# Splitting the intra-chunk matmuls of a linear-attention kernel by head parity, and joining two evictions

**Profiler page.** How to read it: one execution, slowest core, us unless ns; L and a number is a source line. 1 busy time by engine, 2 the same in 40 slices (tenths; PEclk the granted TensorE clock), 3 DMA queues, 4 the chain that set the end, 5 groups by cost and what they waited for, 6 DMA issues and landing times.

```text
span 2193.1 us, 26366 instructions; the slowest of 8 cores (2161.0 to 2193.1 us)
## 1 busy us (share of the span) xinstructions
PE 1808.1 (82%) x9392; PEld 848.3 (39%) x9556; DVE 407.3 (19%) x803; ACT 403.1 (18%) x679; POOL 285.4 (13%) x263
## 2 busy tenths in 40 slices
PE   0777888898787788999868777899977878899986
PEld 0343443343234344444324344444433434444432
DVE  0212121111121212221111121222021121211111
ACT  0131221111013222111002213211011222211101
POOL 2032242110003121000001203000010212100001
PEclk9976879999987787999989687999998888799998
DMA  9129099975620001222541000222453010032264
GB/s 175 17 19 117 1 108 139 156 135 133 180 71 7 32 1 59 87 76 82 174 137 39 20 20 11 87 77 78 115 173 115 1 44 1 15 87 78 73 184 156
DMA packets 127936, 180.01 MB, mean 82 GB/s; under 512 B 58800, under 2 KB 58816, under 8 KB 127424
## 3 DMA queue, kind: packets, MB, share of 16 engines
q1 hardware_dynamic: 73728, 151.03, 23.6%
q0 software_dynamic: 54080, 27.28, 11.8%
HBM read 188.76 MB, written 35.65 MB: 102 GB/s over the span
## 4 chain that ended last, share of the span: by engine, by line
PE 72%; DMA 11%; DVE 6%; issue 5%; ACT 3%; POOL 3%; DVEq 0%; SPq 0%; ACTq 0%; POOLq 0%
PE pF L721 14%; PE pF L729 14%; PE pF L410 11%; PE pF L809 10%; PE pF L587 8%; DMA wdr<-wd_scr 5%; PE pF L469 5%; PE pF L385 2%; DMA wo_bf<-woT 2%; PE pF L512 2%; DMA wgr<-wg_scr 2%; ACT v_tm L477 2%; DVE h1f L633 1%; PE pF L546 1%; PE pF L535 1%
## 5 line engine op out<-in xcount | busy, mean ns | idle before, releaser
L809 PE MATMUL pF<-wdr,h_fm 128*128 128x512 bf16 x1444 | 347.8, 395 | 56.7 <-DMA wdr<-wd_scr 54.6
L721 PE MATMUL pF<-x_fm,wgr 128*128 128x512 bf16 x1508 | 362.8, 381 | 16.2 <-DMA wgr<-wg_scr 10.9
L729 PE MATMUL pF<-x_fm,wur 128*128 128x512 bf16 x1500 | 360.0, 379 | 4.0 <-DMA wur<-wu_scr 2.1
L410 PE MATMUL pF<-x_fm,wqkv_bf 128*128 128x512 bf16 x1000 | 235.5, 397 | 17.0 <-DVE x_fm L395 10.0
L809 PEld LDWEIGHTS pF<-wdr,h_fm 128*128 128x128 bf16 x1472 | 143.6, 101 | 260.1 <-issue 115.5
L743 DVE TENSOR_TENSOR h_fm<-silu_s,pF 128x512 bf16<-128x512 bf16 x192 | 132.0, 688 | 539.6 <-PE pF L729 539.6
L721 PEld LDWEIGHTS pF<-x_fm,wgr 128*128 128x128 bf16 x1536 | 150.1, 98 | 197.4 <-issue 20.4
L729 PEld LDWEIGHTS pF<-x_fm,wur 128*128 128x128 bf16 x1536 | 150.2, 98 | 184.8 <-issue 5.1
L740 ACT ACTIVATE silu_s<-pF 128x512 bf16<-128x512 f32 x192 | 114.6, 597 | 557.5 <-PE pF L721 557.4
L587 PE MATMUL pF<-wo_bf,y_fm 128*128 128x512 bf16 x480 | 174.0, 542 | 9.8 <-issue 9.8
L680 ACT ACTIVATE sqs<-h1f 128x1024 bf16<-128x1024 f32 x64 | 67.3, 1051 | 562.7 <-DVE h1f L828 387.7
(11 more groups left out here) (80 smaller groups left out, 1002.7 us busy)
## 6 DMA issues: line engine op xcount, KB each, us to landing
wdr<-wd_scr SPq DMA_DIRECT2D x256, 256.0 KB, 3.1
wgr<-wg_scr SPq DMA_DIRECT2D x96, 256.0 KB, 2.7
wur<-wu_scr SPq DMA_DIRECT2D x96, 256.0 KB, 2.7
x_tm<-x SPq DMA_DIRECT2D x32, 512.0 KB, 4.4
out<-out_sb SPq DMA_DIRECT2D x32, 512.0 KB, 3.5
wqkv_bf<-wqkvT POOLq DMA_DIRECT2D x8, 768.0 KB, 24.5
wg_scr<-wgT POOLq DMA_DIRECT2D x24, 256.0 KB, 12.8
wu_scr<-wuT POOLq DMA_DIRECT2D x24, 256.0 KB, 13.5
```

What stands on the lines that cost most here:

```text
L410: last = e.matmul(pF[:, b, :], wqkv_bf[:, kc, oc * P:(oc + 1) * P], x_fm[:, kc, :], start=(kc == 0), stop=(kc == DC - 1))
L721: last = e.matmul(pF[:, b, :], wgr[:, slot, kc, :], x1_fm[:, kc, t2 * 512:(t2 + 1) * 512], start=(kc == 0), stop=(kc == DC - 1))
L729: last = e.matmul(pF[:, b, :], wur[:, slot, kc, :], x1_fm[:, kc, t2 * 512:(t2 + 1) * 512], start=(kc == 0), stop=(kc == DC - 1))
L809: last = e.matmul(pF[:, 1 + 2 * j + n2, :], h_fm[:, hc, gc * P:(gc + 1) * P], wdr[:, slot, n2 * 512:(n2 + 1) * 512], start=False, stop=(id ...
```

**Timings so far.**

- times of two runs: 2192.64 and 2402.91 us
- the profiled execution's own time: 2194.61 us
- its span: 2193.1 us
- spans of the 8 cores: 2161.0 to 2193.1 us
- granted TensorE clock, mean of each core: 0.893 to 0.910
- busy: TensorE matmul: 1808.1 us (82%)
- busy: TensorE weight load: 848.3 us (39%)
- busy: VectorE: 407.3 us (19%)
- busy: ScalarE: 403.1 us (18%)
- busy: GpSimd: 285.4 us (13%)

**Task.**

```python
qkv = x @ Wqkv_w.T + Wqkv_b            # q, k, v: (B, 16, L, 64)
k = k * scale
scores = jnp.einsum('bhld,bhmd->bhlm', q, k)
causal = jnp.tril(jnp.ones((L, L), dtype=scores.dtype))
y = jnp.einsum('bhlm,bhmd->bhld', scores * causal, v)
x = _layernorm(x + (y @ out_w.T + out_b))
h = _silu(x @ wg.T) * (x @ wu.T)       # wg, wu, wd: int32 weights * 1/127
x = _layernorm(x + h @ wd.T)
```

**Patch.** The 16 intra matmuls become two operations of eight, first the even heads, then (after the state update) the odd heads. Each waits for its own half of `at_sb` only: `r_at` is replaced by `r_at_e` and `r_at_o`. The 16 cross matmuls become an operation of their own. The two activations that evict banks 5 and 6 become one over 1024 elements.

```diff
-        def y_mm_f(c, g):
-            def y_mm(e):
+        def y_intra_f(c, g, par):
+            def y_intra(e):
                 last = None
-                for h in range(HEADS):
+                for h in range(par, HEADS, 2):
                     pair = h // 2
                     r0 = 64 * (h % 2)
                     last = e.matmul(
...
-                if g > 0:
-                    for h in range(HEADS):
...
+        def y_cross_f(c):
+            def y_cross(e):
+                last = None
+                for h in range(HEADS):
...
                 pl.op("dve", lambda e: e.tensor_tensor(
                     at_sb[:, 0:4, :], pF[:, 1, :], mask4[:], ALU.mult),
-                    reads=[rb[1], r_consts], writes=[r_at] + rh_at)
+                    reads=[rb[1], r_consts], writes=[r_at_e] + rh_at)
...
                 pl.op("pool", lambda e: e.tensor_tensor(
                     at_sb[:, 12:16, :], at_sb[:, 12:16, :], mask4[:],
                     ALU.mult),
-                    reads=[r_consts], writes=[r_at] + rh_at)
+                    reads=[r_consts], writes=[r_at_o] + rh_at)
...
                 pl.op("pe", y_zero_f(), reads=[r_consts],
                       writes=[rb[5], rb[6]])
+                pl.op("pe", y_intra_f(c, g, 0),
+                      reads=[r_v[c], r_at_e, r_consts],
+                      writes=[rb[5], rb[6]])
                 if g < 15:
                     pl.op("pe", s_upd_f(c, g), reads=[r_k[c], r_v[c]],
                           writes=[rb[0]])
-                reads = [r_v[c], r_at, r_consts] + (
-                    [r_Ssb] + r_qk[0:8] if g > 0 else [])
-                pl.op("pe", y_mm_f(c, g), reads=reads,
+                pl.op("pe", y_intra_f(c, g, 1),
+                      reads=[r_v[c], r_at_o, r_consts],
                       writes=[rb[5], rb[6]])
+                if g > 0:
+                    pl.op("pe", y_cross_f(c),
+                          reads=[r_Ssb, r_consts] + r_qk[0:8],
+                          writes=[rb[5], rb[6]])
 
                 def y_ev(e):
-                    e.activation(y_fm[:, 0:4, :], pF[:, 5, :], AF.Copy)
-                    return e.activation(y_fm[:, 4:8, :], pF[:, 6, :],
-                                        AF.Copy)
+                    return e.activation(
+                        y_fm[:].rearrange("p a n -> p (a n)"),
+                        pF[:, 5:7, :].rearrange("p a n -> p (a n)"), AF.Copy)
```

More of the change, by code:

```diff
@@ L213, in build_core_program @@
     r_at = Res()
+    r_at_e, r_at_o = Res(), Res()
     r_y = Res()
@@ L541, in y_mm @@
                         skip_group_check=True)
-                if g > 0:
-                    for h in range(HEADS):
[L544 to L552, removed]
-                return last
-            return y_mm
+                return last
+            return y_intra
+        def y_cross_f(c):
+            def y_cross(e):
+                last = None
+                for h in range(HEADS):
+                    pair = h // 2
+                    r0 = 64 * (h % 2)
+                    last = e.matmul(
+                        pF[r0:r0 + 64, 5 + pair // 4,
+                           (pair % 4) * P:(pair % 4 + 1) * P],
+                        S_sb[r0:r0 + 64, pair * 64:(pair + 1) * 64],
+                        qk_fm[r0:r0 + 64, pair, c * P:(c + 1) * P],
+                        start=False, stop=True,
+                        skip_group_check=True)
+                return last
+            return y_cross
         def s_upd_f(c, g):
@@ L605, in a_tile_rest @@
                     at_sb[:, 0:4, :], pF[:, 1, :], mask4[:], ALU.mult),
-                    reads=[rb[1], r_consts], writes=[r_at] + rh_at)
+                    reads=[rb[1], r_consts], writes=[r_at_e] + rh_at)
                 pl.op("act", lambda e: e.activation(
                     at_sb[:, 4:8, :], pF[:, 2, :], AF.Copy),
-                    reads=[rb[2]], writes=[r_at] + rh_at)
+                    reads=[rb[2]], writes=[r_at_e] + rh_at)
                 pl.op("pool", lambda e: e.tensor_tensor(
                     at_sb[:, 4:8, :], at_sb[:, 4:8, :], mask4[:], ALU.mult),
-                    reads=[r_consts], writes=[r_at] + rh_at)
+                    reads=[r_consts], writes=[r_at_e] + rh_at)
                 pl.op("pe", at_par_f(c, 1), reads=list(r_qk),
@@ L616, in a_tile_rest @@
                     at_sb[:, 8:12, :], pF[:, 3, :], mask4[:], ALU.mult),
-                    reads=[rb[3], r_consts], writes=[r_at] + rh_at)
+                    reads=[rb[3], r_consts], writes=[r_at_o] + rh_at)
                 pl.op("act", lambda e: e.activation(
                     at_sb[:, 12:16, :], pF[:, 4, :], AF.Copy),
-                    reads=[rb[4]], writes=[r_at] + rh_at)
+                    reads=[rb[4]], writes=[r_at_o] + rh_at)
                 pl.op("pool", lambda e: e.tensor_tensor(
```

**Effect.** The edit hardly moved the run time (-0.47%).

The change makes the kernel slightly faster: 2186.16 us against 2197.08 us (medians over 42 and 41 runs), and the ratio of the undisturbed runs is 0.9953 with a 95% interval of [0.9934, 0.9971]. Both medians include some executions in which a die ran slower; the ratio leaves them out. The forecast of 2213 us, above the kernel before, was wrong in sign and outside its range.

A forecast was written before the change was run, and what follows sets the result against it. The prediction took TensorE to set the time in the chunk loop. It summed about +21 us from the order of heads, 0 in chunk 0 and -1 from the eviction: 2193 + 20 = 2213 us, range 2194 to 2230.

The forecast's parts named there:

- grouping the heads costs TensorE time: Intra matmuls, all 32 chunks: eight in a row to one half of the output partitions no longer run two at a time; +28.6 us.
- the pace of the row of score matmuls: Score matmuls, already grouped by parity: 512 took 58.1 us against 29.5 us for 512 alternating intra matmuls.
- what the split saves: Chunk 0: eight even-head matmuls go into the wait for masked scores, which gets no shorter; 0.5 us times 8, 4 us.
- the eviction is worth next to nothing: Banks 5 and 6: one eviction for two saves perhaps 0.1 us in 8 places where TensorE waits; 1 us.
- +21 from the order of heads: The 24 chunks after chunk 0 of each tile: grouping is in full on the path, 24/32 of 28.6 us.
- 0 in chunk 0: The 8 first chunks: the odd half alone takes 0.96 us, as much as all sixteen before, eating up the 4 us saved.
- -1 from the eviction: The sum's term for one eviction of banks 5 and 6 in place of two: 1 us saved.
- the forecast's premise: Chunk loop, from chunk 1 of each tile: TensorE's matmuls follow without a gap; it waits for masked scores only in chunk 0.
- The forecast's strongest rival: Intra matmuls: grouping costs nothing, the 64-row operand slows the score matmuls; 4 + 1 us saved, 2188 us; no separate chance given.

**Why the prediction was wrong.**

**The main cause.** TensorE's clock, which the forecast left at its old level. In the chunk loops (the eight passes over a 512-token tile, together 437.4 us of a core's time before and 424.9 after) it goes between 2.4 and 1.2 GHz: where it was followed, it fell behind idle time of TensorE and came back behind dense work. The kernel before spent 270.0 us of its loops at 1.2 GHz, the changed one 217.9 us. What TensorE does in 52 us at 1.2 GHz takes it half as long at 2.4 GHz, which is 26 us won (an estimate, as if it were busy throughout). The matmuls that the change does not touch show about the same sum: output projection -21.4 us, scores -3.4, output bias -3.2, cross matmuls -1.0, together -29.0 us. It is not a matter of two profiles: the granted clock of whole runs was 0.906 to 0.913 in all 31 runs of the changed kernel that the ratio is formed from, and 0.899 to 0.904 in 28 of the kernel before. With the grouped order of heads as the only edit, the time was 0.9955 of before [0.992, 0.9989], that of the whole change (0.9953).

**Its direction is that of TensorE's work.** With the old order and 64 useless 128x512 matmuls added to the chunks, the kernel was faster as well, 0.9965 [0.994, 0.9991], and its projection fell from 173.3 to 150.6 us. With 14.7 us more idle time in TensorE's waits instead, it was slower, 1.0043 [1.0017, 1.007]. With useless transposes inside TensorE's existing waits for VectorE it took 0.9857 [0.9815, 0.99] of the time. The Trainium skill, on the page "TensorE: Matmul & The Clock Gate", section "What's actually happening", says that "the default state is throttled, and activity releases the throttle"; these runs agree, with 192.4 us at 1.2 GHz in the loops with the useless matmuls against 270.0 us without.

**Right: grouping the heads costs TensorE time; too large: the size.** Forecast were 28.6 us over all chunks and 21 us on the path, at the pace of the row of score matmuls. With the order alone changed, the 16 intra matmuls of a chunk take 1.40 us in place of 0.99 at 1.2 GHz and 0.80 in place of 0.55 at 2.4 GHz (medians), and in the loops they grew by 12.1 us (25.8 to 37.9). In the whole change intra matmuls and state update together grew by 20.4 us, of which 7.7 us lie in what were waits of chunk 0: 12.7 us on the path. Within one half of the output partitions the forecast had the pace right: at 1.2 GHz grouped intra matmuls start 107 ns apart, like the score matmuls. But the row of the scores holds more than that, since the program drains TensorE between their two groups and the second starts 0.42 us behind the last of the first; and where the two intra groups meet, odd heads start beside the last even ones, 5 to 8 ns apart. The same page, section "The mechanism" under "Packing small matmuls", says that small matmuls in different tiles of the array overlap; the trace agrees as far as that alternating halves took 0.57 us for 16 where grouped ones took 0.80, both at 2.4 GHz.

**Right: what the split saves.** The forecast said that the last mask would end no earlier and that the even half would hide in chunk 0's wait. The chain of the changed kernel in chunk 0 shows it (start, duration):

```profile
1843.18 1.16 POOL at_sb L616
...
1845.96 1.16 POOL at_sb L627
1847.12 0.14 issue
1847.26 1.03 PE pF L536 x8
```

VectorE, ScalarE and GpSimd still follow one another, and eight matmuls are left behind the last mask. The waits there fell by 7.7 us (34.5 to 28.5 for the scores, 1.7 to 0 for the copy of S), and the work grew by 8.3 us more than with the order alone (20.4 against 12.1). Without the split, the order alone gave the same time (0.9955 of before against 0.9953), so split and early start are worth nothing beyond the error of these runs.

**Right: the eviction is worth next to nothing.** Alone it gave 0.9982 [0.9954, 1.0009]; with the whole change TensorE's wait for it fell by 1.7 us between the two traces.

**The step that failed** is the sum of terms "+21 from the order of heads, 0 in chunk 0, -1 from the eviction: 2193 + 20". It has no term for the clock, which brought -29.0 us in the untouched matmuls, and its +21 was 12 to 13 us. Per core the loops' balance was: -29.0 untouched matmuls (clock), +20.4 order and split, -7.7 waits of chunk 0, -1.7 eviction, +5.3 wait for VectorE's read, +0.2 the rest: -12.5 us (the ratio makes it about -10 us for the whole kernel). Behind the missing term stands the forecast's premise that from chunk 1 on the matmuls follow one another without a gap: TensorE waits in every one of these chunks for VectorE to read banks 5 and 6, 24 times and 39.4 us in all before. Behind such a gap the clock fell from 1.00 to 0.50 where it was followed, and with these gaps filled it was higher (0.922 over whole runs, against 0.902). The forecast's strongest rival had grouping free of cost (2188 us): near in time by luck, wrong in its reason, since grouping does cost. The profile had the warning in it: the output projection's matmuls of 512 columns took 542 ns each in the kernel before, where those of the same shape in the projection of v took 379 ns.

**Open.** How much of the gain is due to work as such, and how much to the moments at which the idle time comes, was not separated. With idle time added, the projection also fell, to 162.5 us: the clock during it rose in chunks 1 and 2 (0.73 and 0.69 to 0.84 and 0.87) and fell in chunk 3 (0.66 to 0.59). With only the eviction changed it was 167.2 us, so some of this is scatter between profiles.

**What to carry to other kernels.**

Before pricing a change in a loop where TensorE waits a little in every round, read the granted clock there: if it stands at 1.2 GHz for much of the loop, added TensorE work can be repaid; whether removing work there can cost time, no run here tried. Look at rows that the change does not touch; if they move, it is the clock. Here filling TensorE's wait with useless transposes (ratio 0.9857) was worth three times the change.

**What the runs showed that was not expected.**

- 64 matmuls of 128x512 whose output is thrown away make the kernel faster, 0.9965 [0.994, 0.9991]: they take about 18 us and win back more.
- At the place followed here the clock did not fall in the idle time but behind it: it was 1.00 in the 2 us with 0.44 us of work and fell within the next 3 us, while TensorE was busy for all of them (granted 0.64).
- Matmuls with 64 output rows that alternate between the halves of the output partitions go at 36 ns each at 2.4 GHz (0.57 us / 16), grouped by half at 50 ns (0.80 / 16); two groups of different halves overlap where they meet.
- A state update put between two such groups runs into the first of them: the two together took 56.8 us in the loops where they had taken 36.4, 8 us more than the order of heads alone brings.
